# Cross attention of the mixers in two score layouts: maxima by queries, exponentials by keys, split parts stacked by way of DRAM

## What was changed

The scores are made twice. The high and low parts of a head's 32 rows are written to DRAM and read back stacked in 96 rows (high, low, high for the queries; high, high, low for the keys), so that one product of 96 rows gives a score. The first layout, queries on the partitions, serves the maxima alone ("items"). The maxima of a half sequence are split in two parts, transposed, and placed by DMA as two further rows of the stacked queries, against two rows of -1 in the stacked keys. The second layout, keys on the partitions, is a product of 98 rows, which has the maximum taken off; ScalarE takes its exponentials out of four banks into a ring of eight buffers. There is no transpose of the exponentials. Their sums are a product with ones, of the shape of the product with the values. Twelve items lead; the others stand between sixteen "quads" (four heads by 128 keys) by a fixed plan.

Removed blocks of the functions shown above are left out.

```diff
-PAIRS = LH * 4 // 2
+KROWS = 3 * LD
+QUADS = 16
+LEAD = tuple(("max", 0, m) for m in range(8)) + (("turn", 0, 0),) + tuple(("max", 1, m) for m in range(3))
+PLAN = {0: ([("max", 1, 3)], [], [("max", 1, 4)]), 1: ([("max", 1, 5)], [], [("max", 1, 6)]),
+        2: ([("max", 1, 7)], [], [("turn", 1, 0)]), 3: ([("max", 2, 0)], [], [("max", 2, 1)]),
+        4: ([("max", 2, 2)], [], [("max", 2, 3)]), 5: ([("max", 2, 4)], [], [("max", 2, 5)]),
+        6: ([("sums", 0, 0)], [("max", 2, 6)], [("max", 2, 7)]), 7: ([("turn", 2, 0)], [("recip", 0, 0)], [("max", 3, 0)]),
+        8: ([("max", 3, 1)], [("max", 3, 2)], [("max", 3, 3)]), 9: ([("max", 3, 4)], [], [("max", 3, 5)]),
+        10: ([("max", 3, 6)], [], [("max", 3, 7)]), 11: ([("turn", 3, 0)], [("sums", 1, 0)], [("recip", 1, 0)]),
+        12: ([], [], []), 13: ([], [], []), 14: ([("sums", 2, 0)], [], [("recip", 2, 0)]), 15: ([], [], [])}
+ORDER = list(LEAD) + [item for n in range(QUADS) for part in PLAN[n] for item in part]
+ITEMS = len(ORDER)
+PSUM_ITEMS = sum(o[0] in ("max", "turn") for o in ORDER)
+FIRST_ADDS = (2, 2, 2, 1, 1, 1, 1, 1, 1, 0, 0, 0, 0, 0, 0, 0, 0)
+SECOND_ADDS = (0, 0, 0, 0, 0, 0, 0, 0, 0, 0, 0, 2, 4, 3, 3, 0, 0)
+KEYS_IN = 16
...
-        h2 = [[sb(f"h_{part}{b}", [P, NT, D], F32R) for part in ("hi", "lo")] for b in range(2)]
-        cx2 = [[sb(f"cx_{part}{b}", [P, NT, D], F32R) for part in ("hi", "lo")] for b in range(2)]
+        h_hi = [t[:].rearrange("p c t -> p (c t)").rearrange("p (j d) -> p j d", j=NT).bitcast(F32R) for t in hT]
+        keys = two("keys", [P, LH, D], F32R)
+        tops, tops2 = two("tops", [P, 2, QUADS]), [sb(f"tops_parts{g}", [P, 2, QUADS], F32R) for g in range(2)]
+        shift = [sb(f"shift{g}", [2 * QUADS, P], F32R) for g in range(2)]
+        rec = sb("rec16", [P, QUADS])
...
+        cx_hi = work[:, 0:NT * D].rearrange("p (j d) -> p j d", j=NT).bitcast(F32R)
+        sums, rec_b = work[:, NT * D:NT * D + D], cth[:].rearrange("p k t -> p (k t)")
...
+        def probT(p, k):
+            return view(2 * LH * D, 7, D)[:, k, :] if k < 7 else xn[2 * p % 4][:, 0, :]
...
+            written = itertools.accumulate(itertools.repeat(16))
+            def write_part(stack, s, at, j, part):
+                sp.dma_start(stack[s, at:at + LD, j * HPT:(j + 1) * HPT].rearrange("d r c -> r d c"), part
+                             ).then_inc(sy["stack_out"], 16)
+                return next(written)
+            def stack_keys(s):
+                if s >= 2:
+                    sp.wait_ge(sy["turned_psum"], 4 * QUADS * (s // 2))
+                sp.wait_ge(sy["cx_hi_ready"], s + 1)
+                sp.wait_ge(sy["cx_lo_ready"], s + 1)
+                for j in range(NT):
+                    write_part(dr["keys_rows"], s, 0, j, cx_hi[:, j, :].bitcast(F32))
+                    write_part(dr["keys_rows"], s, LD, j, cx_hi[:, j, :].bitcast(F32))
+                    done = write_part(dr["keys_rows"], s, 2 * LD, j, cx[:, j, :])
+                sp.wait_ge(sy["stack_out"], done)
+                sp.dma_start(keys[s % 2][0:KROWS, :, :].bitcast(F32), dr["keys_rows"][s]).then_inc(sy["keys_in"], 16)
+            def stack_queries(s, j):
+                b = s % 2
+                sp.wait_ge(sy["gated_ready"], 2 * MH * (s // 2 + 1))
+                sp.wait_ge(sy["h_hi_ready"], NT * s + j + 1)
+                write_part(dr["queries_rows"], s, 0, j, h_hi[b][:, j, :].bitcast(F32))
+                write_part(dr["queries_rows"], s, 2 * LD, j, h_hi[b][:, j, :].bitcast(F32))
+                sp.wait_ge(sy["h_lo_ready"], NT * s + j + 1)
+                sp.wait_ge(sy["stack_out"], write_part(dr["queries_rows"], s, LD, j, h[b][:, j, :]))
+                if s + j:
+                    sp.wait_ge(sy["queries_in"], 16 * (NT * s + j))
+                heads = slice(j * HPT, (j + 1) * HPT)
+                sp.dma_start(queries[b][0:KROWS, heads, :].bitcast(F32), dr["queries_rows"][s, :, heads]
+                             ).then_inc(sy["queries_in"], 16)
+            def place_shift(p, u):
+                s, g, b = group(p, u)
+                sp.wait_ge(sy["item_used"], ITEMS * p + ORDER.index(("turn", u, 0)) + 1)
+                sp.dma_start(queries[b][KROWS:KROWS + 2, g * HPT:(g + 1) * HPT, :].bitcast(F32),
+                             shift[g][:].bitcast(F32)).then_inc(sy["shift_in"], 16)
...
-                sp.wait_ge(sy["cx_lo_ready"], first + 1)
+                stack_keys(first)
                 load_cx(second)
+                for j in range(NT):
+                    stack_queries(first, j)
+                place_shift(p, 0)
+                for j in range(NT):
+                    stack_queries(second, j)
+                stack_keys(second)
                 if p + 1 < npair:
-                    sp.wait_ge(sy["cx_lo_ready"], second + 1)
                     load_cx(second + 1)
-                if p + 2 < npair:
-                    for s in (first, second):
-                        sp.wait_ge(sy["resid_ready"], NT * (s + 1))
-                        load_rows(s + 4)
+                for u in range(1, 4):
+                    place_shift(p, u)
...
+            for b in range(2):
+                sy.link(pool, "pool_link", pool.memset(keys[b][minus, :, :].bitcast(F32), -1.0))
...
+                act.wait_ge(sy["y_psum"], 2 * MH * (s // 2 + s % 2))
+                act.activation(cx_hi[:], cx[:], ACT.Copy).then_inc(sy["cx_hi_ready"], 1)
...
             def decays(k):
+                if k % (2 * MH) == 0:
+                    act.wait_ge(sy["keys_in"], KEYS_IN * (k // MH + 1))
...
+            def exponentials(n, r):
+                e = 4 * n + r
+                act.wait_ge(sy["turned_psum"], e + 1)
+                if n >= 2 and r == 0:
+                    act.wait_ge(sy["ret_psum"], n - 1)
+                act.activation(probT(n // QUADS, e % 8), bank(2 + e % 4), ACT.Exp).then_inc(sy["sexp_ready"], 1)
+            def returned_copy(p, u):
+                s, g, b = group(p, u)
+                at = 4 * p + u
+                act.wait_ge(sy["ret_psum"], 4 * (at + 1))
+                if at:
+                    act.wait_ge(sy["recT_psum"], 2 * at - 1)
+                act.activation(sums, bank(7), ACT.Copy).then_inc(sy["acc_used"], 1)
+                act.activation(y[b][:, g, :], bank(6), ACT.Copy, scale=gamma).then_inc(sy["acc_used"], 1)
...
+                for s in (first, second):
+                    for j in range(NT):
+                        high(s, j)
+                for n in range(QUADS):
+                    for r in range(HPT):
+                        if r == 2 and n % 4 == 1 and n > 1:
+                            returned_copy(p, n // 4 - 1)
+                        exponentials(QUADS * p + n, r)
+                returned_copy(p, 3)
+                if p + 1 < npair:
+                    rows_copy(first + 2)
+                    rows_copy(second + 2)
...
+            def project_part(s, j, kc):
+                ins = pe.matmul(bank(2 + 4 * (s % 2) + j), hT[s % 2][:, kc, j * P:(j + 1) * P], w_mo[:, kc, :],
+                                start=(kc == 0), stop=(kc == KC - 1))
+                if kc == KC - 1:
+                    ins.then_inc(sy["out_psum"], 1)
...
-            def scores(q):
-                b, n = (q // PAIRS) % 2, q % PAIRS
-                g, lc, r = pair_at(n)
+            def maxima_scores(p, u, m, at):
+                s, g, b = group(p, u)
+                if m == 0:
+                    pe.wait_ge(sy["queries_in"], 16 * (NT * s + g + 1))
+                    pe.wait_ge(sy["keys_in"], KEYS_IN * (s + 1))
+                hd = g * HPT + m // 2
+                for k in range(2):
+                    lc = 2 * (m % 2) + k
+                    ins = pe.matmul(bank_pair(place(at))[:, k, :], queries[b][0:KROWS, hd, lc * P:(lc + 1) * P],
+                                    keys[b][0:KROWS, hd, :], start=True, stop=True)
+                ins.then_inc(sy["item_psum"], 1)
+            def turn_maxima(p, u, at):
+                s, g, b = group(p, u)
+                pe.wait_ge(sy["tops_ready"], 4 * p + u + 1)
+                pe.transpose(bank(place(at))[0:2 * QUADS, 0:P],
+                             tops2[g][:].rearrange("p k q -> p (k q)").bitcast(F32), ident).then_inc(sy["item_psum"], 1)
+            def turn_sums(p, u, to):
+                pe.wait_ge(sy["acc_used"], 2 * (4 * p + u) + 1)
+                for lc in range(4):
+                    ins = pe.matmul(to[:, lc * HPT:(lc + 1) * HPT], sums[:, lc * P:(lc + 1) * P],
+                                    ident.rearrange("p (r d) -> p r d", r=HPT)[:, :, 0], start=True, stop=True)
+                return ins
+            def turn_recips(p, u, to):
+                pe.wait_ge(sy["rec_ready"], 4 * p + u + 1)
+                for lc in range(4):
+                    ins = pe.transpose(to[:, lc * P:(lc + 1) * P], rec_b[:, lc * P:(lc + 1) * P], ident)
+                return ins
+            def item(p, at):
+                kind, u, m = ORDER[at]
```

(199 more changed lines are left out.)

158 lines of the change are left out of this document (22 added, 136 removed).

## What the kernel has to compute

```python
def _L1_xattn_ref(q, k, v, gamma):
    N_HEAD = 8
    B, Dq, Lq = q.shape            # 8, 256, 512: the 256 rows are split into 8 heads of 32
    Dv, Lk = (v.shape[-2], v.shape[-1])
    h = N_HEAD
    dq = Dq // h
    dv = Dv // h
    qh = q.reshape(B, h, dq, Lq)
    kh = k.reshape(B, h, dq, Lk)
    vh = v.reshape(B, h, dv, Lk)
    scale = 1.0 / jnp.sqrt(jnp.asarray(dq, dtype=q.dtype))
    qk = jnp.einsum('bhdq,bhdl->bhql', qh, kh) * scale
    sm = jax.nn.softmax(qk, axis=-1)
    ret = jnp.einsum('bhql,bhdl->bhdq', sm, vh)
    ret = ret.reshape(B, Dv, Lq)
    return gamma * ret
...
    x = x + _L1_attn_ref(_layernorm(x, axis=-1), ...)
    x = x + _L1_xattn_ref(_layernorm(x, axis=-1), ctx_2048, ctx_2048, L1_xattn_gamma)
    x = x + _L1_ffn_ref(_layernorm(x, axis=-1), ...)
```

## Baseline

| | before |
|---|---|
| median of 3 runs | 3319.46 us (3312.68 to 3322.75) |
| the profiled execution | 3311.74 us, span 3310.0 us, granted TensorE clock 0.967 |
| TensorE (PE) busy over the span | 3029.6 us, 92% |
| VectorE, ScalarE, GpSimd busy | 2342.0, 1597.1, 802.6 us |
| first score to last sum with the attended rows, four pairs | 2021.9 to 2130.8, 2213.7 to 2314.9, 2394.1 to 2494.0, 2570.7 to 2658.8 us |
| starts of the products of one score step | 0.23 to 0.24 us apart, two heads at a time |

### Profiler output for the unedited kernel

How to read it: one execution, slowest core, us unless ns; L and a number is a source line. 1 busy time by engine, 2 the same in 40 slices (tenths; PEclk the granted TensorE clock), 3 DMA queues, 4 the chain that set the end, 5 groups by cost and what they waited for, 6 DMA issues and landing times. The chain is left out here.

```text
span 3310.0 us, 61052 instructions
## 1 busy us (share of the span) xinstructions
PE 3029.6 (92%) x22689; PEld 2432.8 (73%) x22689; DVE 2342.0 (71%) x4405; ACT 1597.1 (48%) x3656; POOL 802.6 (24%) x968
## 2 busy tenths in 40 slices
PE   7999999997998799999999869898999969999999
PEld 5666566664887688888888746666667658888888
DVE  5666666664765588888888666877785867777776
ACT  3333333342221455555555426556575756555555
POOL 1221122112554111111111152241423012222222
PEclk9999999998998899999999979999999989999999
DMA  6324233221111577777777621212110032222222
GB/s 261 128 76 175 103 128 123 101 96 39 40 46 33 197 243 239 243 249 246 242 244 241 237 78 65 77 47 68 48 59 20 8 126 88 74 74 77 74 74 71
DMA packets 144825, 401.85 MB, mean 121 GB/s; under 512 B 39056, under 2 KB 47760, under 8 KB 131680
## 3 DMA queue, kind: packets, MB, share of 16 engines
q1 hardware_dynamic: 106176, 323.30, 28.4%
q0 software_dynamic: 18976, 50.45, 5.1%
q10 hardware_dynamic: 19456, 25.18, 2.2%
HBM read 344.09 MB, written 54.76 MB: 120 GB/s over the span
## 5 line engine op out<-in xcount | busy, mean ns | idle before, releaser
L1465 POOL DMA_INDIRECT xg<-normed_rows,idx x128 | 125.5, 980 | 671.1 <-PE psum L1547 590.0
L2651 POOL TENSOR_TENSOR mixf<-act 128x256 f32<-128x256 f32 x128 | 143.5, 1121 | 472.1 <-DVE act L2927 472.1
L174 POOL TENSOR_SCALAR ve<-mv 128x1 f32<-128x1 f32 x112 | 36.8, 328 | 834.5 <-DVE mv L774 587.4
L1562 PE MATMUL psum<-xT_hi,wgu_hi 128*128 128x192 f32 (+1 forms) x1536 | 228.5, 271 | 4.2 <-ACT aT_lo L1529 4.2
L1562 PE MATMUL psum<-xT_lo,wgu_hi 128*128 128x192 f32 (+1 forms) x1536 | 223.2, 268 | 0.0
L1562 PE MATMUL psum<-xT_hi,wgu_lo 128*128 128x192 f32 (+1 forms) x1536 | 222.6, 267 | 0.0
L1601 DVE TENSOR_TENSOR wgu_lo<-wgu,wgu_hi 128x1408 fp32r<-128x1408 f32 x128 | 202.5, 1623 | 21.9 <-ACT wgu_hi L1489 21.7
L1562 PEld LDWEIGHTS psum<-xT_hi,wgu_hi 128*128 128x128 f32 (+1 forms) x1536 | 190.8, 183 | 28.8 <-ACT wgu_hi L1489 21.5
L1502 ACT ACTIVATE eth<-psum 128x192 f32<-128x192 f32 (+1 forms) x192 | 63.2, 329 | 297.6 <-PE psum L1562 297.6
L2019 ACT ACTIVATE scratch<-psum,smin 128x512 f32<-128x512 f32 x256 | 173.7, 686 | 59.4 <-DVE smin L2411 56.6
L2411 DVE TENSOR_REDUCE smin<-psum 128x2 f32<-128x1024 f32 x128 | 155.6, 1218 | 59.7 <-PE psum L2173 37.9
(11 more groups left out here) (436 smaller groups left out, 8591.7 us busy)
## 6 DMA issues: line engine op xcount, KB each, us to landing
wgu<-in_w_gu_dram SPq DMA_DIRECT2D x64, 1408.0 KB, 6.0
w_slot<-w_split SPq DMA_DIRECT2D x21, 2048.0 KB
wd<-in_w_d_dram SPq DMA_DIRECT2D x64, 512.0 KB, 8.7
w_raw<-in_w_dram SPq DMA_DIRECT2D x128, 256.0 KB, 2.6
expert_out<-yo ACTq DMA_DIRECT2D x64, 256.0 KB, 5.2
w_slot<-w_split SPq DMA_DIRECT2D x28, 512.0 KB
wd<-in_w_d_dram SPq DMA_DIRECT2D x64, 192.0 KB, 9.0
w_split<-w_slot SPq DMA_DIRECT2D x4, 2048.0 KB
```

What stands on the lines that cost most here:

```text
L1465: pool.indirect_dma_start(out=xg[b][0:w, t, :], out_offset=None, in_=rows, in_offset=bass.IndirectOffsetOnAxis(ap=idx[b][0:w, t:t + 1], ax ...
L1562: ins = pe.matmul(bank(2 + m)[0:w, gu * CAP:(gu + 1) * CAP], wgu2[b][wp][:, gu, kc, m0:m0 + w], xT2[b][xp][:, kc, :], start=(i == 0 and kc ...
L2651: pool.tensor_tensor(mixf[:, g % LAG, :], act2[:, g % LAG, 0, :], act2[:, g % LAG, 1, :], ALU.add).then_inc(sy["f_mix"], 1)
```

## A guess before measuring

TensorE was taken as near its bound in the last attention stretch, VectorE as carrying gathered rows too in earlier ones. Three stretches gain, the last goes to 95 from 88.1 us; sum -7 us, so 3313 us, range 3282 to 3350.

## Timing with the edit

Change in run time: +8.2%.

The changed kernel takes 3592.64 us (median of 8 runs, 3588.95 to 3597.21) against 3318.28 us before (8 runs of the same kernel). The ratio is 1.0824, 95% interval 1.0809 to 1.084: 8.2% slower, +274 us. The span of the profiled execution is 3590.2 us against 3310.0, and TensorE's busy time is nearly the same, 3042.3 us against 3029.6. So the time went into waits, not into more work.

A forecast was written before the change was run, and what follows sets the result against it.

The forecast's parts named there:

- What falls away: Last attention stretch: transposes of exponentials (TensorE, 35.1 us), both sets of copies (VectorE's 21.8 us) and readouts of sums are removed.
- TensorE's time: Last attention stretch: scores made twice, value product and product of ones come to 65 us against 75.
- The trip of the queries through DRAM: Before the first scores: queries go to DRAM and back, estimated 7 us more for stores and a load.
- The second sequence's keys: Attention stretches: with the queries, 6 MB through one chain, late for the fourth quad, 8 us each, on the slower side.
- the way to the slower side: Strongest slower case: second sequence's keys and queries late, 8 us in each stretch, ending at 3345 us; slower had chance 0.38.
- The twelve maxima that lead: Start of the last stretch: 12 x 1.22 us on VectorE plus some 6 us of residual and norm, 21 us.
- The sixteen quads: After the lead: 3.4 to 4.1 us each, VectorE and TensorE waiting for each other through one pair of banks, 58 us.
- its 28 us for trips: Part of the sum for queries going through DRAM and back, put at 7 us for stores and a load.
- its own stretches: Four attention stretches: about 101 against 108.9, 97 against 101.2, 97 against 99.9, 95 against 88.1 us; sum given as -7.
- The tail: End of the last attention stretch, after the sixteen quads: 9 us.

## Review

### Why the prediction was wrong

The prediction said 3313 us (range 3282 to 3350), no clear change; the kernel took 3592.64, 8.2% more.

**The main cause.** The change stacks split parts of keys and queries by way of DRAM, in one DMA queue, and TensorE waits for the ends of that chain: 156 us for the second sequence's keys and 55 us for the first queries, over four pairs of sequences. Most of the chain is stores that keep only a quarter of the DMA engines' time busy, because a store of a part has a leading dimension of 4: the profile shows a DMA share of 0.24 to 0.26 and 81 to 102 GB/s while only stores were in flight. With the same bytes stored as runs of 128 rows the share was 0.86 where stores ran alone, and the kernel took 3446.44 us, 146 us less. With all stores left out it took 3384.56 us, and with the loads issued ahead of need as well 3336.54 us, 0.5% over the kernel before. In this order, the steps from 3592.6 us down to the kernel before are 146 us for the spread of the stores, 62 us for the rest of them, 48 us for the loads and their place in the queue (26.8 of them seen as waits of TensorE for loads), and 15 to 18 us for the layouts themselves (against medians of 3321.56 and 3318.28 us). The kernels at 3446.44 and 3384.56 us were executed once each, so the steps are good to some 14 us. The Trainium skill states this rule for the spread, in "DMA: Bandwidth & Descriptors", section "Why a DMA increments its semaphore by 16 and not by 1": the number of DMA engines is the largest up to 16 that divides the slowest dimension (not of size 1) of both access patterns. The traces agree: a share of 0.24 to 0.26 with 4 in front, 0.86 with 128.

**Step by step.**

- *What falls away* was named rightly: transposes of 35.1 us and copies of 21.8 us in the last pair are gone, the maxima cost 38.9 us where the minima cost 39.0, and exponentials fell from 687 to 602 ns, which the sum did not have. But TensorE's time, put at 65 us against 75, did not fall: without any wait for DMA it was busy for 82.7 us in the last pair's stretch, against 83.1 before.
- *The trip of the queries through DRAM* was put at 7 us, from a row of another store: 512 KB landing in 3.4 us. This store had another shape, and TensorE idled 13.9 us in the first pair. The size of the row was carried over, not the pattern of the access. With stores of 128 rows the longest such wait was 5.8 us, so 7 us would have fitted those.
- *The second sequence's keys* were the failed step. The prediction named them, as the way to the slower side, with 8 us in each pair, and left them out of its sum. They cost 32.9 us in the last pair and 40.6 in the first, since the queue reaches their stores only behind four rounds of stores and loads and the placing of the first maxima: the trace has the first store of queries at 2031.9 us and the last keys at 2133.0, where TensorE wanted them at 2092.5. The chain was never added up. With the times measured, four rounds at some 12 us, 11 us of waiting for the first maxima, 20 us for six stores and 9 for the load of keys make 88 us, where TensorE leaves 61.
- *The twelve maxima that lead*, put at 21 us, took 23.4 us in the change and 22.2 without the trips. Nearly right.
- *The sixteen quads* (four heads by 128 keys each, with the other items between) were put at 3.4 to 4.1 us each, 58 us. Without any wait for DMA they took 4.57 us with two maxima and up to 6.2 us with three items, 74.5 us in the last pair. TensorE was busy for 66.1 us of them, more than the 58 by itself: 5.9 us are small products that turn maxima, sums and reciprocals, for which the sum had no term, and the first score products still ran at the lower clock (four in 2.05 us, later in 1.09). It waited another 7.4 us for VectorE, which has to read each pair of scores before the next can be written to the one pair of banks. With its 28 us for trips left out, the prediction's sum was a gain of some 36 us (its own stretches add up to -8, not -7); the run without trips shows a loss of 15 to 18. So some 50 us of the miss of 280 are the layouts' and the rest the trips'. The last pair's stretch went from 88 us to 104.
- *The tail*, put at 9 us, took 7.5.

When only the keys of the second sequence were taken out of the chain, the kernel took 3484.58 us: 108 us less, not 156, as 38.5 us came back as a wait for the maxima to be placed by the same queue. Here a single queue in program order passed its delay on to what stood behind it.

What stays open: how much of the last 15 to 18 us is the pair of banks that all maxima share, how much the small products, and how much the lower clock of the lead; no run separates them. How much of the whole 274 us is lower clock behind the waits was not separated either. An order of the queue with the second keys in front, with the stores kept, was not tried.

### What to carry to other kernels

Before a trip through DRAM is put on a path that an engine waits for, write out the whole chain of the queue in order, with the measured time of each store and load, and set its end against the moment of need; a fear that is named but not summed is not in the forecast. Read the leading dimension of each DMA's access patterns: the 3.4 us of a store of 512 KB told nothing of these stores, which lead with 4. And 57 us of transposes and copies on two engines, taken away, gave nothing here: the second set of scores, the product with ones and the small products kept TensorE as busy as before, and the lead let it idle behind VectorE.

### What the hardware showed that was not expected

TensorE's clock fell in the gaps that the change makes, and the work behind a gap paid for it. In the change it was granted at 0.50 from 2114 to 2123.5 us while all engines waited (1.2 GHz, the lower of its two levels). Even without a single wait for DMA the lead of twelve maxima alone was enough, as two rows of the last pair show, of the kernel with no stores and with its loads ahead of need (3336.54 us):

```profile
2570.00:2590.00 20.00, 17.57 (x53) 8.59 (x51) 13.37 (x22) 6.31 (x19) 5.37 (x12) 1.00 0.59 156
2590.00:2610.00 20.00, 9.94 (x22) 5.86 (x23) 14.67 (x18) 3.72 (x7) 3.44 (x3) 0.57 0.01 2
```

TensorE was busy for 9.94 of 20 us there, beside 17.57 in the stretch before, and a pair of products by queries took 1.22 us where it took 0.73 later, in stretches granted 1.00. Letting TensorE idle behind VectorE was thus paid for twice.
